# Layer 1's second expert matrix as stationary weights, with a separate step that turns the result back

### What is the reference?

```python
probs = softmax(einsum('ntd,de->nte', x, gate_w)).transpose(0, 2, 1)
g, m = top_k(probs, 256)                              # 8 experts, 4 sequences
xin = vmap(lambda xb, mb: xb[mb])(x, m)               # 128 features
h = gelu(einsum('nekd,edf->nekf', xin, w1))           # 512 hidden
h = einsum('nekf,efd->nekd', h, w2)                   # <- the matrix of the change
out = zeros.at[flat_idx].add((g[..., None] * h).reshape(-1, d))
x = x + attention(x) * silu(out)
```

### Which lines change?

The second product had the hidden values of 128 tokens as weights and the 128 columns of the matrix moving, 16 matmuls a unit, and gave the result with tokens on partitions. Now the four pieces of the matrix are the weights and 512 tokens move, 4 matmuls a unit, and the result has features on partitions. ScalarE copies it to SBUF (into x_in, free by then), and one step later four transposes turn it back into PSUM, where VectorE weighs it. Weighing, scattering, the bank counts and the table of the feeding follow: the table now counts 1.8 us for the product and 0.9 us for the turning, where it counted 3.6 us for the product.

```diff
-TURN, UP, DOWN = 0, 3, 8
+TURN, UP, DOWN, BACK = 0, 3, 8, 9
...
             if slot in (8, 9, 10, 11) and (piece == DOWN or list_at(s) >= 0):
-                clock += FOUR
+                clock += FOUR if list_at(s) >= 0 else FOUR / 2
...
-        if piece == TURN:
+        if piece in (TURN, BACK):
             clock += FOUR
...
+def pair_after_list(s):
+
+    return 4 + 2 * ((first_pair(s) + 2 * (s >= LAG) + (list_at(s) >= 0)) % 2)
...
                 u, piece = unit_at(s, -1)
-                if piece == DOWN:
+                if piece == BACK:
                     scatter(u)
...
                 if u:
-                    act.wait_ge(S("hid_ps"), 2 * u)
+                    act.wait_ge(S("back_ps"), u)
                 A(x_in[:], ps[:, bank, :], ACT.Copy).then_inc(S("x_in_ready"), 1)
+
+            def keep_y(u):
+                bank = pair_bank()
+                act.wait_ge(S("y_ps"), u + 1)
+                act.wait_ge(S("hid_ps"), 2 * u + 2)
+                A(x_in[:], ps[:, bank, :], ACT.Copy).then_inc(S("y_kept"), 1)
...
-                if piece == DOWN or list_at(s) >= 0:
+                if piece == DOWN:
+                    keep_y(u)
+                if list_at(s) >= 0:
                     pair_bank()
                 if piece == TURN:
                     keep_x_in(u)
+                if piece == BACK:
+                    pair_bank()
...
-                b_ = ps[:, pair_after_scores(s), :]
-                dve.wait_ge(S("y_ps"), u + 1)
+                b_ = ps[:, pair_after_list(s), :]
+                dve.wait_ge(S("back_ps"), u + 1)
...
+                if unit_at(s, -1)[1] == BACK:
+                    weigh(unit_at(s, -1)[0], s - 1)
                 feed(s, 1)
...
                 feed(s, SLOTS - 2)
-                if piece == DOWN:
-                    weigh(u, s)
...
-            def down(u, j, s):
-                if j == 0:
-                    down_bank[0] = pair_bank("weighed", u + 1)
-                    assert down_bank[0] == pair_after_scores(s)
+            def down(u, q):
+                if q == 0:
+                    down_bank[0] = pair_bank("y_kept", u + 1)
                     pe.wait_ge(S("hid_ready"), 2 * u + 2)
-                for q in range(4):
-                    m = M(ps[:, down_bank[0], j * P:(j + 1) * P], hid[:, q, j * P:(j + 1) * P], w2[u // 2 % 2][:, q, :],
-                          start=(q == 0), stop=(q == 3))
-                if j == 3:
+                m = M(ps[:, down_bank[0], :], w2[u // 2 % 2][:, q, :], hid[:, q, :], start=(q == 0), stop=(q == 3),
+                      skip_group_check=True)
+                if q == 3:
                     m.then_inc(S("y_ps"), 1)
+
+            def turn_back(u, s):
+                bk = pair_bank("weighed", u + 1)
+                assert bk == pair_after_list(s)
+                pe.wait_ge(S("y_kept"), u + 1)
+                for j in range(4):
+                    m = nc.tensor.transpose(ps[:, bk, j * P:(j + 1) * P], x_in[:, j * P:(j + 1) * P], ident[:])
+                m.then_inc(S("back_ps"), 1)
...
                 if piece == DOWN:
-                    for j in range(4):
-                        down(u, j, s)
-                        feed(s, 8 + j)
+                    for q in range(4):
+                        down(u, q)
+                        feed(s, 8 + q)
...
                 if piece == TURN:
                     turn_rows(u)
+                if piece == BACK:
+                    turn_back(u, s)
```

More of the change, by code:

```diff
@@ L126, in first_pair @@
         piece, b = unit_at(q)[1], q // 64 + 1
-        n += 2 * (0 <= q - LAG < STEPS) + 2 * (piece == UP) + (piece == DOWN) + (list_at(q) >= 0) + (piece == TURN)
+        n += 2 * (0 <= q - LAG < STEPS) + 2 * (piece == UP) + (piece == DOWN) + (list_at(q) >= 0) + (piece in (TURN, BACK))
         n += b < B and q % 64 in FRONT_AT
```

### What did one profiled run look like?

How to read it: one execution, slowest core, us unless ns; L and a number is a source line. 1 busy time by engine, 2 the same in 40 slices (tenths; PEclk the granted TensorE clock), 3 DMA queues, 4 the chain that set the end, 5 groups by cost and what they waited for, 6 DMA issues and landing times.

```text
span 1695.4 us, 21156 instructions
## 1 busy us (share of the span) xinstructions
PE 1399.1 (83%) x7736; PEld 581.4 (34%) x7736; DVE 1349.3 (80%) x2170; ACT 1001.8 (59%) x1253; POOL 697.6 (41%) x425
## 2 busy tenths in 40 slices
PE   4778978967967885778888898998999998999866
PEld 2544544434434453222223233323333232333211
DVE  7599899899989997988887777878877878787711
ACT  5256755775685640036576656665666667566686
POOL 0399389868449612014112246131256222221220
PEclk9699999989989985569899999999999999999978
DMA  8354455245134324002102104111214121210120
GB/s 273 114 170 143 148 177 177 68 164 169 68 113 174 112 66 124 2 20 86 46 9 45 33 7 120 27 27 31 45 14 119 33 46 13 45 33 11 17 72 17
DMA packets 76291, 134.71 MB, mean 79 GB/s; under 512 B 10806, under 2 KB 44598, under 8 KB 76086
## 3 DMA queue, kind: packets, MB, share of 16 engines
q1 hardware_dynamic: 61596, 116.57, 21.8%
q0 software_dynamic: 14592, 16.79, 5.5%
HBM read 107.51 MB, written 32.11 MB: 82 GB/s over the span
## 4 chain that ended last, share of the span: by engine, by line
PE 41%; DVE 29%; issue 13%; ACT 12%; POOL 3%; DMA 1%; SPq 0%; DVEq 0%; POOLq 0%; ACTq 0%
DVE top L1485 12%; PE ps L2010 10%; PE ps L1988 7%; ACT big L991 6%; DVE h_ring L1149 6%; PE ps L1998 4%; PE ps L2059 4%; PE ps L2069 3%; DVE hc_ring L1156 3%; POOL h_ring L506 2%; PE ps L1837 2%; DVE places L1465 2%; PE ps L1723 1%; PE ps L1662 1%; PE ps L1714 1%
## 5 line engine op out<-in xcount | busy, mean ns | idle before, releaser
L1485 DVE TENSOR_REDUCE top<-ps 128x1 f32<-128x512 f32 x1024 | 646.4, 683 | 188.8 <-PE ps L1988 185.4
L991 ACT ACTIVATE big<-ps 128x1024 f32<-128x1024 f32 x512 | 493.7, 1027 | 313.7 <-PE ps L1998 312.0
L506 POOL TENSOR_TENSOR h_ring<-dtx,b_ring 128x1024 f32<-128x1024 f32 x128 | 305.3, 2404 | 175.6 <-DVE y L1248 79.3
L1988 PE MATMUL ps<-k_op,q_op 48*128 48x512 bf16 x1024 | 279.3, 413 | 73.6 <-DVE top L1485 68.0
L1149 DVE TENSOR_TENSOR_SCAN h_ring<-ps,h_ring 128x1024 f32<-128x1024 f32 x128 | 289.6, 2279 | 15.6 <-POOL h_ring L506 10.7
L2010 PE MATMUL ps<-big,v_grp 128*32 128x512 f32 x2048 | 289.6, 639 | 4.7 <-ACT o_T L999 4.0
L643 POOL DMA_INDIRECT acc_dram<-y_out,row x64 | 100.7, 1573 | 422.0 <-DVE y_out L1531 382.1
L1998 PE MATMUL ps<-q_op,k_op 51*128 51x512 bf16 x1024 | 206.6, 403 | 53.7 <-ACT big L991 38.6
L1988 PEld LDWEIGHTS ps<-k_op,q_op 48*128 48x128 bf16 x1024 | 66.3, 94 | 389.5 <-DVE top L1485 318.4
L714 ACT ACTIVATE ps<-dt_,a_neg 128x1024 f32<-128x1024 f32 x128 | 143.0, 1127 | 86.7 <-DVE h_ring L1149 84.2
L1723 PE MATMUL ps<-hc_ring,ident 128*128 128x512 f32 x384 | 182.9, 601 | 0.0
(11 more groups left out here) (232 smaller groups left out, 1615.3 us busy)
## 6 DMA issues: line engine op xcount, KB each, us to landing
b_ring<-b_dram SPq DMA_DIRECT2D x128, 512.0 KB, 3.9
q_op<-ops_dram SPq DMA_DIRECT2D x32, 192.0 KB, 3.6
k_op<-ops_dram SPq DMA_DIRECT2D x32, 192.0 KB, 4.6
ops_dram<-qk_parts SPq DMA_DIRECT2D x7, 768.0 KB, 3.5
w<-in_w POOLq DMA_DIRECT2D x16, 256.0 KB, 3.7
ops_dram<-qk_parts SPq DMA_DIRECT2D x7, 512.0 KB, 4.5
x_all<-in_x SPq DMA_DIRECT2D x4, 512.0 KB, 6.4
xn_all<-slots_dram SPq DMA_DIRECT2D x4, 512.0 KB, 6.1
```

The source lines that it names most:

```text
L506: nc.gpsimd.tensor_tensor(h_sb[i], dtx[:, h], b_sb[i], ALU.mult).then_inc(S("bx_ready"), 1)
L991: A(big[r % 2][:, 2 * pair:2 * pair + 2].rearrange("p j c -> p (j c)"), banks(bank, 2), ACT.Exp, scale=HD ** -0.5).then_inc(S("exp_done"), 1)
L1485: V.tensor_reduce(top2[:, c, h * NBLK + k:h * NBLK + k + 1], b_, AX_X, ALU.max).then_inc(S("top_done"), 1)
L1988: M(bank("top_done", n + 1), q_op[r, o, k * P:(k + 1) * P], k_op[r, o, cols[c]], start=True, stop=True).then_inc(S("s_ps"), 1)
```

### How long did it take before?

| what | value |
|---|---|
| time, median of 3 | 1698.05 us |
| the profiled execution: time, span | 1697.25 us, 1695.4 us |
| TensorE matmul (PE) busy | 1399.1 us (83%) |
| VectorE (DVE) busy | 1349.3 us (80%) |
| ScalarE (ACT) busy | 1001.8 us (59%) |
| GpSimd (POOL) busy | 697.6 us (41%) |
| 1200 to 1300 us: PE, DVE, ACT busy | 91.54, 73.93, 64.54 us |
| 1400 to 1500 us: PE, DVE, ACT busy | 90.90, 78.98, 66.64 us |
| chain that ended last | PE 41%, DVE 29%, issue 13%, ACT 12% |

### What happened to the run time?

The kernel needs nearly the same time, 0.39% more.

The changed kernel takes 1705.93 us (median of 8 runs, 1701.68 to 1708.12) against 1698.03 us before (8 runs, 1697.40 to 1699.32). The ratio is 1.0039, with a 95% interval of 1.0028 to 1.005: slower by about 8 us.

What follows compares the result with a forecast made beforehand. TensorE, about 90% busy in layer 1's expert steps, was taken as the bound. Its work gave 0 to -8 us, less waiting 3 to 5 us, 3 to 5 us given back: net about -5 us, 1693 us, between 1683 and 1705 us.

Steps and rivals of the forecast that it cites:

- The product's saving: Layer 1, each expert unit's second product on TensorE: 4.4 us of short matmuls replaced by 3.4 to 4.0 us of long ones.
- The transposes: Four added on TensorE per unit to turn the product back: 0.66 us as busy time or 0.44 us in the chain.
- ScalarE's copy hides: Copy of 597 ns a unit, 9.6 us in all, placed after the step's two exponentials, when ScalarE would wait for TensorE.
- A third to a half of the wait for the weighing goes: Scores waited 10.5 us in 14 of 16 units for VectorE's weighing; 3 to 5 us of it was to go.
- The third bank use and the later exponentials: Third bank use in the turning step, exponentials 0.6 us later after each long step: estimated to give back 3 to 5 us.
- The new table helps: Feeding table puts fewer maxima into the long step, more elsewhere; part of the 3 to 5 us off the weighing wait.
- The stated way to the other side: Turning step waits for copy and VectorE, 0.6 to 0.9 us a unit, no stream gain: about 1706 us; slower: chance 0.24.

### Why was the prediction wrong?

The forecast was 1693 us, 5 us faster; measured were 1705.9 us against 1698.0 us, 8 us slower.

**The main cause.** The new form of the product saves TensorE next to nothing, 0.13 us a unit, so there is nothing to pay for the rest, and about half of the 8 us is lost before anything is turned back. With the product changed and everything else left as it was, TensorE spent 64.9 us in it over the 16 units at full clock, against 66.9 us. Yet this kernel took 1704.4 us, and 1702.3 us with the new feeding table, against 1698 us. So about 4 of the 8 us are lost with the product alone. In the trace of the kernel with the old table the item that grows is half clock: over the 192 steps with expert units, the time lost at half clock rose from 17.3 to 23.2 us, 5.9 us, more than the whole loss of those steps (740.3 to 745.6 us). That the clock is the reason is not shown; what stays open says why. The turning step (copy, transposes, later weighing) adds the remaining 3.6 us, roughly sized; over the 192 steps it is 4.1 us (744.1 to 748.2 us).

**The product's saving (predicted 0.4 to 1.0 us a unit, measured 0.13 us).** This is the step that failed, and the term that was mis-sized. I set eight short instructions, 1.09 us in the chain, times four against eight long ones at 1.72 us for four. Both figures were off. The 1.09 us stood between two pairs of maxima, and sixteen in a row take 1.98 us, so times four is 4.36 us where the chain of that unit adds up to 1.98 + 1.09 + 1.09 = 4.16 us. And 1.72 us was the shorter of two pieces: the other four of the same product have 1.93 us, and the first four start 0.17 us ahead of their piece of the chain, so 2 x 1.72 = 3.4 us should have been some 3.8 us (an estimate: 1.72 + 0.17 + 1.93), with one pair of maxima inside instead of two. Measured alike, on the same unit and with the same maxima inside, the two take 4.71 and 4.57 us. Busy time misled in the same direction: 73.9 us for the old product includes two units that fell into half clock, 6.0 and 5.3 us of TensorE's time instead of 4.1. Both forms move 2048 columns a unit, and the weight loads lay behind the matmuls already: with the product alone its loads were busy for 20.5 us instead of 63.6 us over the execution, and that bought 2 us. The Trainium skill says as much in "TensorE: Matmul & The Clock Gate", section "Step-by-step: what each phase is for": the next weights load while this tile's matmul runs. The trace agrees, with 0.13 us a unit for 24 loads fewer. By the Trainium skill's page "FP8 and Floating Point Precision", section "TensorE Precision Notes", true fp32 takes four passes through the array; an estimate from it is 2048 x 4 / 2.4 GHz = 3.4 us a unit for either form. The traces have 4.18 us for the old form and 4.06 us for the new with some five maxima inside, and 3.81 us for the new with two.

**The transposes (0.44 to 0.66 us a unit predicted, 0.57 us measured).** The size was right, 9.1 us in all. TensorE's busy time over the execution comes out near nil as forecast (1399.1 to 1400.5 us), but over the 192 steps it is 8.1 us more, of which 4.0 us are time lost at half clock. Whether the transposes lengthen the kernel depends on what stands around them. With three of the four left out of the changed kernel it took 1709.0 us, no less than 1705.9 us, and the 192 steps 747.5 us against 748.2 us. With the new product alone and the old table, the four made where nobody waits for them cost 6.1 us over the 192 steps (745.6 to 751.7 us), though the times show only 2.3 us (1704.4 to 1706.7 us); the second trace gains some 4 us ahead of these steps.

**ScalarE's copy hides.** That held: ScalarE had waited 48.1 us ahead of 11 copies, and TensorE waited only 0.7 us for copies into x_in over the 192 steps.

**A third to a half of the wait for the weighing goes, 3 to 5 us.** Wrong in sign, and too large from the start: the 10.5 us were the idle time of the weight loads, while the matmuls waited 4.6 us. TensorE's wait rose from 4.6 to 7.9 us (weight loads: 10.5 to 13.7 us). The wait moved to the next step as expected, but VectorE has two reductions before it there as well. With the table of before it was 14.4 us.

**The third bank use and the later exponentials give back 3 to 5 us.** No row stood behind this estimate, and no run has these two by themselves. All that the turning step adds, transposes included, is 3.6 us with the new table.

**The new table helps.** It had a share in the 3 to 5 us of the wait; right in sign, far too small. With the table of before put back the change took 1723.2 us, so the table is worth 17 us to it (11.7 us over the 192 steps), and 2 us to the kernel without a turning step (1704.4 to 1702.3 us). It hardly brings the weighing forward: from the last transpose to the second pair of scores it is 2.12 us with the old table and 2.15 us with the new. It gives TensorE 2.5 maxima to do in that time instead of 0.9.

**The stated way to the other side, 1706 us,** met the time by luck and the mechanism in part. Its terms, 0.6 to 0.9 us in each of 16 units, add up to 10 to 14 us, which is 1708 to 1712 us. The turning step does wait for VectorE, hardly for the copy, and the shorter stream does bring next to nothing; that about half of the loss comes with the product alone stood in none of its terms. I gave it too little weight because I took the product's saving as read.

**What stays open.** Why the kernel with the new product alone is 4 to 7 us slower. Half clock lasts longer in its trace, but that is one trace each, and the runs speak only in part for the clock as the reason. The mean clock of the 14 runs of the two kernels with the new product alone is 0.911 to 0.916, before it is 0.913 to 0.917. The eight runs of the changed kernel follow it: 1701.7 to 1701.8 us at 0.918 and 0.919, 1705.9 to 1708.1 us at 0.913 to 0.916. But at the same mean clock of 0.914 the kernel before took 1696.4 to 1698.0 us and the one with the new product alone and the new table 1702.8 to 1703.0 us. And with the old product and the turning step half clock took 24.7 us of the 192 steps, so it does not hang on the new product. No run here forces the clock one way.

### What carries over to other kernels?

Cutting the number of weight loads brought next to nothing here, where the loads lay behind the matmuls; look for them between the matmuls first. Compare the two forms from start to start over the same stretch with the same neighbours, not by busy time or by pieces of a chain with different ones. In a loop that several engines share in order, a new handoff costs by what the waiting engine still has to do while it waits: here the same turning step cost about 19 us or about 4 us (14.3 or 4.1 us over the 192 steps), according to how the maxima were spread around it. So re-tune the spread before judging such a step, and judge the part that is meant to pay alone first. Where times of a kernel differ by some us from run to run, compare the same steps of the traces too: here the transposes that nobody waits for cost 6.1 us over the 192 steps and 2.3 us by the times.

### What did the hardware show that was not expected?

- An fp32 product of 512 tokens by 512 by 128 took 4.18 us as 16 matmuls of 128 columns and 4.06 us as 4 of 512 columns at full clock, with some five bf16 maxima between its parts. With two maxima between them the second took 3.81 us: about 0.18 us for each interruption of the product by maxima (1.0 instead of 2.4 interruptions a unit), more than the 0.13 us that the form of the product brought.
- Half clock (1.2 instead of 2.4 GHz) came in short stretches though TensorE was about 89% busy over these steps, and its lost time differed by up to 9.5 us between kernels that do nearly the same work (17.3 us before, 26.8 us in the change with the old table). Such a difference is larger than what the change moved in TensorE's work.
- Removing 4.9 us of TensorE's work from a kernel whose TensorE is 89% busy over these steps did not shorten it: 1709.0 us against 1705.9 us, and 747.5 against 748.2 us over the 192 steps.
- The same 38 steps took 127.3 to 127.8 us or 123.1 to 123.5 us in the traces of eight kernels, with half clock over some 27 or some 18.5 us of them.
